# W2 products of the context in pairs across the end of attention in a decoder layer, with raw q kept in SBUF

## What was changed

The 20 jobs become 10 pairs, two jobs in one PSUM bank and with one semaphore. Five pairs stand behind f32 products (scores or context) of the tiles 60 to 62, one behind the last context and the second leaf product, two behind the last output projection, and two in the second block, at steps -1 and 0, in the place of constant products. The raw q is loaded once, a tile earlier, to a place that both blocks keep (`q_restT`), and W2 has a place of its own. The second block finds all of y but tile 63 loaded in c; the last four rows of each of its first two c's are copied from SBUF to SBUF. The stores of tile 63's y and of the last pairs are issued in the second block. `qw` is loaded in three parts, sq in six, g is made in six, the fill of six products at the head is left out, and c's hi halves are made elsewhere in the order of ScalarE.

```diff
-SQ_AT, SQ_OUT_AT, Q0_AT, W2_AT = 8, 50, 2, NT - BT - 2
+SQ_AT, SQ_OUT_AT, Q0_AT, W2_AT, RAW_AT = 8, 50, 2, NT - BT - 2, NT - BT - 1
 QBLOCKS = -(-ROWS // TOK)
-TAIL_JOBS = {TAIL: (0, 1, 2, 3), TAIL + 1: (4, 5, 6, 7), TAIL + 2: (8, 9, 10), TAIL + 3: (11, 12, 13)}
-LAST_JOBS = range(14, NJ)
-STORES = {TAIL + 1: (0, 4), TAIL + 2: (4, 8), TAIL + 3: (8, 11), NT: (11, NJ)}
-JOB_BANK = [1] * 11 + [1, 3, 4] + [1, 0, 3, 4, 1, 0]
-FILL_PRODUCTS = {"y": 6, "c": 2, "a": 6, "u": 1, "z": 2}
-GROUPS = ((0, 4), (4, L))
-TILT_AT = {1: 1, 6: 2, 11: 3, 17: 4}
-SQ_PARTS = 4
+PAIRS = NJ // 2
+BEHIND_SCORES = {TAIL: 0, TAIL + 1: 2, TAIL + 2: 4}
+BEHIND_CONTEXT = {TAIL: 1, TAIL + 1: 3, TAIL + 3: 5}
+LAST_PAIRS = (6, 7)
+FILL_PAIRS = {"a": 8, "z": 9}
+IN_ATTENTION = 2 * min(FILL_PAIRS.values())
+STORES = {TAIL + 1: (0, 4), TAIL + 2: (4, 8), TAIL + 3: (8, 10)}
+LAST_STORE = (10, IN_ATTENTION)
+FILL_PRODUCTS = {"c": 2, "u": 1}
+GROUPS = ((0, 4), (4, IN_ATTENTION * P // NQ), (IN_ATTENTION * P // NQ, L))
+TILTS = (0, 2 * NQ, TOK, 2 * TOK, 3 * TOK, 4 * TOK, ROWS)
+TILT_AT = {-2: 1, 1: 2, 6: 3, 11: 4, 17: 5}
+SQ_PARTS = (0, 2, 8, 16, 24, L)
...
+def weigh_rows(pe, cst, j, dst):
+
+    n, at = job_rows(j), j * P
+    raw, at = (cst["q0T"], at) if at < TOK else (cst["q_restT"], at - TOK)
+    for k in range(KT):
+        ins = pe.matmul(dst[0:n, :], raw[:, k, at:at + n], cst["w2"][:, k, :], start=(k == 0), stop=(k == KT - 1))
+    return ins
...
+        cst["w2"] = sb("w2", [P, KT, D])
+        cst["y_nat"] = [sb(f"y_nat{u}", [P, D]) for u in range(2)]
+        home = cst["home"] = sb("home", [P, 3, HC * TOK])
+        cst["q_restT"] = home[:, 0, 0:KT * (ROWS - TOK)].rearrange("p (k t) -> p k t", k=KT)
...
+        at_home = [cst["home"][:, n, :].rearrange("p (c t) -> p c t", t=TOK) for n in range(3)]
+        qT = at_home[0:2]
+        kT = [at_home[2], sb("kT1", [P, HC, TOK])]
...
+        def pair_ps(n):
+            bank = score_ps[:, 0, :] if n == LAST_PAIRS[-1] else proj_ps[1][:]
+            return bank.rearrange("p (j d) -> p j d", j=2)
+
+        STAGED = (0, 6, 10, IN_ATTENTION)
...
+        cst["last_stage"] = stage(*LAST_STORE)
...
+                def load_first_c():
+
+                    sp.wait_ge(y_stored[0], 16 * GB * (NT // 2))
+                    sp.wait_ge(y_stored[1], 16 * GB * (NT // 2 - 1))
+                    for b in range(2):
+                        sp.dma_start(cst["c_nat"][b][:, 0, :], y_rows[b, 0:P, :]).then_inc(c_in[b], 16)
+                        sp.dma_start(cst["c_nat"][b][0:P - GB, 1, :], y_rows[b, P:2 * P - GB, :]).then_inc(c_in[b], 16)
...
-                    if T == TAIL:
+                    if T == RAW_AT:
                         sp.wait_ge(score_done, TAIL)
                         for n in range(1, QBLOCKS):
-                            cols = slice(n * TOK, min((n + 1) * TOK, ROWS))
-                            sp.dma_start(raw_qT(n), by_rows(qT_all)[:, :, cols]).then_inc(qT_in[n], 16)
+                            lo, hi = n * TOK, min((n + 1) * TOK, ROWS)
+                            sp.dma_start(cst["q_restT"][:, :, lo - TOK:hi - TOK], by_rows(qT_all)[:, :, lo:hi])\
+                                .then_inc(qT_in[n], 16)
...
-                store_y(NT - 1)
-                store_qw(NT)
-                for u in range(2):
-                    sp.wait_ge(y_stored[u], 16 * GB * (NT // 2))
+                load_first_c()
+                sp.wait_ge(qw_stored, 16 * 4)
+                sp.wait_ge(y_done, NT)
                 for b in range(2):
-                    sp.dma_start(cst["c_nat"][b][:], y_rows[b].rearrange("(c p) d -> p c d", p=P)).then_inc(c_in[b], 16)
-                sp.wait_ge(qw_stored, 16 * 7)
+                    sp.dma_start(cst["c_nat"][b][P - GB:P, 1, :], y_nat[(NT - 1) % 2][b:P:L, :]).then_inc(c_in[b], 16)
...
+                def weigh_pair(n):
+                    if n == 0:
                         pe.wait_ge(w2_in, 16)
                         emptied(1)
-                    if j == JOB_BANK.index(3):
+                    elif n == LAST_PAIRS[-1]:
                         pe.wait_ge(sub_done, NT)
-                    if j == JOB_BANK.index(0):
-                        pe.wait_ge(gate_split, 1)
-                    same = [i for i in range(j) if JOB_BANK[i] == JOB_BANK[j]]
-                    if same:
-                        pe.wait_ge(qw_copied, same[-1] + 1)
-                    n, block = job_rows(j), j * P // TOK
-                    pe.wait_ge(qT_in[block], 16)
-                    cols = slice(j * P % TOK, j * P % TOK + n)
-                    for k in range(KT):
-                        ins = pe.matmul(job_ps(j), raw_qT(block)[:, k, cols], raw["w2"][:, k, :], start=(k == 0),
-                                        stop=(k == KT - 1))
+                    else:
+                        pe.wait_ge(qw_copied, n)
+                    pe.wait_ge(qT_in[2 * n * P // TOK], 16)
+                    for i in range(2):
+                        ins = weigh_rows(pe, cst, 2 * n + i, pair_ps(n)[:, i, :])
                     ins.then_inc(qw_done, 1)
...
-                        jobs = TAIL_JOBS[T]
                         project_v(T + 1, 0)
-                        weigh_rows(jobs[0])
                         project_v(T + 1, 1)
-                        weigh_rows(jobs[1])
                         scores(T + 1)
-                        weigh_rows(jobs[2])
+                        if T in BEHIND_SCORES:
+                            weigh_pair(BEHIND_SCORES[T])
                         project_out(T - 1)
                         if T == NT - 1:
                             fuse_leaves(0)
-                        for j in jobs[3:]:
-                            weigh_rows(j)
                         context(T)
                         if T == NT - 2:
                             fuse_gate()
+                        if T == NT - 1:
+                            fuse_leaves(1)
+                        if T in BEHIND_CONTEXT:
+                            weigh_pair(BEHIND_CONTEXT[T])
                         continue
                     q = QK + 2 + 4 * T
                     project_qk(q)
@@ -547,10 +552,9 @@
                     project_qk(q + 2)
                     scores(T + 1)
                     project_qk(q + 3)
-                fuse_leaves(1)
                 project_out(NT - 1)
-                for j in LAST_JOBS:
-                    weigh_rows(j)
+                for n in LAST_PAIRS:
+                    weigh_pair(n)
...
+                def pair_out(n):
+                    act.wait_ge(qw_done, n + 1)
+                    act.activation(stage(2 * n, 2 * n + 2), pair_ps(n), ACT.Copy).then_inc(qw_copied, 1)
...
-                        jobs = TAIL_JOBS[T]
+                        if T - 1 in BEHIND_CONTEXT:
+                            pair_out(BEHIND_CONTEXT[T - 1])
                         v_out(T + 1, 0)
-                        qw_out(jobs[0])
                         v_out(T + 1, 1)
-                        qw_out(jobs[1])
-                        qw_out(jobs[2])
+                        if T in BEHIND_SCORES:
+                            pair_out(BEHIND_SCORES[T])
                         exp(T + 1)
-                        for j in jobs[3:]:
-                            qw_out(j)
...
+                for n in (BEHIND_CONTEXT[NT - 1],) + LAST_PAIRS:
+                    pair_out(n)
...
-        qw = sb("qw", [NQ + 1, L, D])
+        qw = cst["home"][0:NQ + 1, 1:3, :].rearrange("p h (b d) -> p (h b) d", d=D)
+        late_stage = sb("late_stage", [P, NJ - IN_ATTENTION, D])
...
+                def store_late():
+                    sp.wait_ge(late_copied, len(FILL_PAIRS))
+                    full = NJ - 1
+                    sp.dma_start(qw_rows[IN_ATTENTION * P:full * P, :].rearrange("(j p) d -> p j d", p=P),
+                                 late_stage[:, 0:full - IN_ATTENTION, :]).then_inc(qw_stored, 16)
+                    sp.dma_start(qw_rows[full * P:ROWS, :], late_stage[0:job_rows(full), full - IN_ATTENTION, :])\
+                        .then_inc(qw_stored, 16)
...
+                load_sq(0)
                 load_q(0)
-                load_sq(0)
                 load_qw(0)
-                sp.dma_start(qw[NQ:NQ + 1, :, :], b_l.rearrange("(a b e) -> a b e", a=1, b=1).broadcast_to([1, L, D]))\
-                    .then_inc(bias_in, 16)
+                load_bias(0)
+                for i in range(GB):
+                    sp.dma_start(y_rows[:, NB - GB + i, :], cst["y_nat"][(NT - 1) % 2][i * L:(i + 1) * L, :])\
+                        .then_inc(y_stored[(NT - 1) % 2], 16)
                 load_q(1)
-                load_qw(1)
-                for n in range(1, QBLOCKS):
-                    load_qT(n)
...
+                load_sq(1)
+                lo, hi = LAST_STORE
+                sp.dma_start(qw_rows[lo * P:hi * P, :].rearrange("(j p) d -> p j d", p=P), cst["last_stage"])\
+                    .then_inc(qw_stored, 16)
```

(151 more changed lines are left out.)

11 lines of the change are left out of this document (removed).

## The computation

```python
x = layernorm(x + attn(x, Wq, Wkv, Wo))
# cross-attention of c = x (32, 256, 256) with q = ctx (32, 77, 256)
s = (c @ w_c + b_c)[:, :, None] + (q @ w_q + b_q)[:, None, :] + einsum('bcd,bqd,d->bcq', c, q, w_cq) + b_cq
a = softmax(s, axis=2)
c2q = einsum('bcq,bqd->bcd', a, q)
q2c = einsum('bc,bcd->bd', softmax(max(s, axis=2), axis=1), c)[:, None, :]
z = concatenate([c, c2q, c * c2q, c * q2c], -1) @ W_l.T + b_l      # W_l.T = W1, W2, W3, W4
x = layernorm(x + z)
gate = sigmoid((x @ fWq.T) @ routers.T)
x = layernorm(x + (leaf_probs(gate) @ leaf_values) @ Wout.T + Wout_b)
```

## Baseline

| | us |
|---|---|
| median of 3 runs | 1299.44 (1299.04 to 1301.64) |
| the profiled execution | 1297.11 |
| its span | 1295.3 |
| PE busy | 1255.9 (97%) |
| DVE, ACT, POOL busy | 871.6, 574.3, 423.2 |

### Profiler output for the unedited kernel

How to read it: one execution, slowest core, us unless ns; L and a number is a source line. 1 busy time by engine, 2 the same in 40 slices (tenths; PEclk the granted TensorE clock), 3 DMA queues, 4 the chain that set the end, 5 groups by cost and what they waited for, 6 DMA issues and landing times. The chain is left out here.

```text
span 1295.3 us, 43908 instructions
## 1 busy us (share of the span) xinstructions
PE 1255.9 (97%) x18840; PEld 1095.6 (85%) x18840; DVE 871.6 (67%) x2075; ACT 574.3 (44%) x1242; POOL 423.2 (33%) x413
## 2 busy tenths in 40 slices
PE   9999999999999999999999999998789999999996
PEld 7888888888888888888888888886679999999995
DVE  5566666666666666666766666665247787878886
ACT  5233332323323232332333323232278888888883
POOL 0021121211111110210211211111057888888885
PEclk9999999999999999999999999998889999999998
DMA  6011111011111101101011110003451121111111
GB/s 203 11 39 30 56 39 47 24 38 35 40 38 31 38 23 51 38 24 46 23 38 41 19 36 26 18 27 121 137 172 41 57 69 64 59 57 57 58 50 49
DMA packets 66217, 67.13 MB, mean 52 GB/s; under 512 B 11719, under 2 KB 58088, under 8 KB 66024
## 3 DMA queue, kind: packets, MB, share of 16 engines
q1 hardware_dynamic: 65736, 63.80, 16.7%
q10 hardware_dynamic: 288, 0.52, 0.1%
HBM read 44.98 MB, written 19.31 MB: 50 GB/s over the span
## 5 line engine op out<-in xcount | busy, mean ns | idle before, releaser
L837 POOL TENSOR_TENSOR prob<-prob,rowinv 128x512 f32<-128x512 f32 x64 | 67.4, 1053 | 514.8 <-DVE rowinv L697 514.8
L379 PE MATMUL proj_ps<-xT_hi,w_hi 128*128 128x512 f32 x512 | 208.5, 407 | 0.9 <-DVE qT L669 0.6
L704 DVE STREAM_TRANSPOSE probT<-prob 32x512 f32<-32x512 f32 x256 | 180.0, 703 | 40.3 <-POOL prob L837 37.7
L379 PE MATMUL proj_ps<-xT_hi,w_lo 128*128 128x512 f32 x512 | 201.0, 393 | 0.0
L379 PE MATMUL proj_ps<-xT_lo,w_hi 128*128 128x512 f32 x512 | 200.4, 391 | 0.0
L464 PE MATMUL o_ps<-wo_hi,vecT_hi 128*128 128x256 f32 x512 | 143.7, 281 | 1.3 <-DVE vecT_lo L773 1.3
L464 PE MATMUL o_ps<-wo_hi,vecT_lo 128*128 128x256 f32 x512 | 143.1, 280 | 0.0
L464 PE MATMUL o_ps<-wo_lo,vecT_hi 128*128 128x256 f32 x512 | 142.8, 279 | 0.0
L589 ACT ACTIVATE prob<-prob 128x512 f32<-128x512 f32 x64 | 40.5, 632 | 210.2 <-DVE prob L688 210.1
L683 DVE TENSOR_REDUCE rowmax<-score_ps 128x16 f32<-128x512 f32 x64 | 44.3, 692 | 120.3 <-PE score_ps L433 120.3
L623 ACT ACTIVATE vecT_hi<-vecT_ps 128x1024 fp32r<-128x1024 f32 x64 | 65.7, 1027 | 123.8 <-PE vecT_ps L448 123.8
(11 more groups left out here) (178 smaller groups left out, 3110.9 us busy)
## 6 DMA issues: line engine op xcount, KB each, us to landing
x_res<-in_x_rows_dram SPq DMA_DIRECT2D x64, 128.0 KB, 2.1
y_rows<-y_nat SPq DMA_DIRECT2D x256, 32.0 KB, 1.6
c_nat<-y_rows SPq DMA_DIRECT2D x32, 256.0 KB, 2.7
out_dram<-y SPq DMA_DIRECT2D x64, 128.0 KB, 1.8
x_cols<-in_xT_dram SPq DMA_DIRECT2D x15, 512.0 KB, 4.3
q_nat<-in_ctx_dram SPq DMA_DIRECT2D x32, 77.0 KB
q_row<-in_ctx_dram SPq DMA_DIRECT2D x19, 128.0 KB, 3.4
qw<-qw_rows SPq DMA_DIRECT2D x1, 2156.0 KB
```

The lines of the kernel that those rows point to most:

```text
L379: ins = pe.matmul(dst[:], w[:, j, k, cols], t[:, k, :], start=(m == 0), stop=(m == 5))
L704: ins = dve.transpose(probT[b * L:(b + 1) * L, :, (b % 2) * L:(b % 2 + 1) * L], prob[b * L:(b + 1) * L, :, :])
L837: pool.tensor_tensor(prob[:], prob[:], rowinv[:].unsqueeze(2).broadcast_to([P, NH, L]), ALU.mult).then_inc(prob_done, 1)
```

## Measured

New time over old: 0.9835, so faster.

| | before | changed |
|---|---|---|
| median | 1299.30 us (1299.04 to 1301.64, 4 runs) | 1278.03 us (1277.46 to 1279.91, 4 runs) |
| ratio | | 0.9835, 95% interval 0.9818 to 0.9852 |
| profiled execution | 1297.11 us | 1278.29 us |
| its span | 1295.3 us | 1276.5 us |
| PE busy | 1255.9 us | 1249.7 us |

The change makes the kernel 21.3 us faster by the medians and 18.8 us by the two spans. The 2.5 us between are differences from run to run: the profiled execution of before lies 2.2 us under its own median. The traces are therefore read for the 18.8 us.

What follows compares the result with a forecast made beforehand. TensorE was taken to bound the last attention tiles and first cross-attention steps, with the first block's end between them. Savings of 13.2 + 6.4 = 19.6 us, less 1.6 for unseen waits, gave 18: 1281.5 us, between 1276 and 1287.5.

Steps and rivals of the forecast that it cites:

- 13.2 in the last attention tiles: Last attention tiles: early raw q load, moved and uncut weighings and a filled wait, less a new wait, save net 13.2 us.
- 6.4 in the passage between the two blocks: PE's last product to first row maximum: 11.9 us becomes 0.5 eviction, 1.5 block change and 3.5 head, saving 6.4 us.
- 1.6 us of reserve: Whole kernel: 1.6 us taken off the summed saving of 19.6 us for waits not seen.
- The 6.14 us of standing and 2 us of slow products go: Tile 60: raw q loads go out one tile earlier, removing PE's 6.14 us wait and an estimated 2 us of slow products.
- Four weighings moved out of attention's products save 3.5 us: Last attention tiles: four of twenty weighings move to the passage, where PE waits anyway, saving 3.5 us.
- Six weighings no longer cut into fp32r products, 1.2 us: Last attention tiles: six weighings no longer stand between fp32r products, saving an estimated 1.2 us.
- The 1.34 us ahead of the last output projection are filled, and a new wait of 1 us comes: End of attention: a pair fills the 1.34 us wait; about 1 us of new wait comes between context 62 and its projection.
- Behind it, the saved 1.93 us wait for c is taken back by late evictions and a tilt on ScalarE: Second block: the 1.93 us wait for c goes, but late evictions and a second small tilt take about as much back.
- The road named as strongest for a slower kernel: First cross-attention steps: PE stays slow without fill products (12 us), late stores delay c (9 us): 1302 us; chance slower 0.02.

## Afterwards

### Why the prediction was right

The prediction was 1281.5 us, in a range from 1276 to 1287.5; the kernel took 1278.03 us. It built 18 us out of 13.2 in the last attention tiles and 6.4 in the passage between the two blocks, less 1.6 us of reserve; the two traces differ by 18.8 us, the medians by 21.3. Part of the close fit is luck: against the sum, attention gave 0.7 us less, the passage 1.0 more, the part behind it took back 2.2 us and not 1.6, and 1.1 us came from the code before tile 59, which is nearly the same in both.

**The main cause** is that two waits for DMA went away at which TensorE stood. The loads of the raw q went out in tile 60 and were needed at once: TensorE stood for 6.14 us. With only these loads (and those of three tree weights behind them) issued in tile 59, the stretch from the row maximum of tile 59 to the last residual sum of attention fell from 71.52 to 63.72 us: 7.8 of the 18.8 us. And the first block ended only when its last stores had landed: in the passage the kernel before took 17.13 us from the last residual sum to the first row maximum of the second block, the changed one 7.90. With the changed kernel's last q W2 store put back into the first block and waited for, it took 11.73 us, with tile 63's y sent through DRAM 10.35, and with both 12.31. So 4.4 of the passage's 9.2 us are these two waits, with some 0.5 us of products at 1.2 GHz behind them, and together with the raw q 12.2 of the 18.8 us are shown by edits. Taken out of the changed kernel instead, the early load is worth less: with the loads late again, the same stretch of attention grew by 4.5 us, so that by this count 8.9 us are shown. The other 4.8 us of the passage are read from traces alone, of before and of the kernel with both put back: 1.6 are the two jobs fewer behind the last projection (5.59 and 3.99 us from the last residual sum to the end of ScalarE's last copy), 1.2 a shorter way from there to the second block (5.60 and 4.44), where the issue of the last loads of c takes 1.41 us instead of 2.19, and 2.1 the shorter head of that block, where six fill products at a granted clock of 0.50 and a long tilt stood (5.94 and 3.88). The other 2.8 us of that stretch of attention are read from the traces too: two of the four jobs moved (1.6 us) and the filled wait (0.6 us); the rest is not traced.

Step by step (a weighing is one job of q W2 products):

- *The 6.14 us of standing and 2 us of slow products go*: right, 8.1 us predicted, 7.8 measured with that edit alone. It isn't additive with the pairs: late loads in the changed kernel cost 4.5 us, since the pairs ask for this q later (PE waits 2.66 us then).
- *Four weighings moved out of attention's products save 3.5 us*: right in kind; only the price of a job was measured. A pair behind the scores takes 1.65 us from its first product to the next projection's first (887.74 to 889.39 us), so 0.82 us a job and 3.3 us for four.
- *Six weighings no longer cut into fp32r products, 1.2 us*: wrong, about 0.1 us. With two jobs between them, two v projections took 4.71 us (from the first product to the scores), without them 3.04: 0.84 us a job, against 0.82 behind f32 products. So a switch between f32 and fp32r products cost next to nothing here. This is the one clearly mis-sized term of the attention sum.
- *The 1.34 us ahead of the last output projection are filled, and a new wait of 1 us comes*: right, the first is gone and the new wait is 0.72 us.
- To PE's last product the traces differ by 12.45 us (from the row maximum of tile 59: 76.71 to 64.26) where 13.2 were predicted. The four steps above sum to 11.8 us as measured.
- *The passage, from PE's last product to the first row maximum, saves 6.4 us*: 7.4 measured (11.94 to 4.56). The block change took 0.5 us behind ScalarE's last copy and not 1.5; the head took 3.4 us where 3.5 were predicted, and its end waits for the load of sq, not for products: the row maximum starts at 915.92 us, and the scores end at 915.08.
- *Behind it, the saved 1.93 us wait for c is taken back by late evictions and a tilt on ScalarE*: the wait for c went, but this cause is wrong. From the first row maximum of the second block to the end the kernel before took 358.4 us and the changed one 360.6, 2.2 us more; with the same code there, but the raw q loaded late, it took 355.9 us, so that the evictions and the tilt took nothing back that shows. What came back is the lower level of the clock. In the changed trace PE ran at 1.2 GHz for most of the stretch from 920 to 928 us, where the pair ahead of z's first product took 2.98 us, and 2.05 at 2.4 GHz; between the third and the fourth row maximum, 1.0 us more than in the execution with the late load; and behind the last row maximum, 1.4 us more. With the pair moved a step on, z began 3.2 us earlier in an execution in which the clock did fall.
- The road named as strongest for a slower kernel was a low clock in the first steps (12 us) and c late in each step (9 us). The clock did fall in the first steps, at 3.6 us against the execution without it; c was late in no step.

The Trainium skill, "DMA: Bandwidth & Descriptors", section "Anatomy of one DMA — SWDGE (gpsimd) path", says of transfers issued through GpSimd that their fixed cost is about 2 us, most of it the wait for the write to be confirmed rather than the setup. These transfers are SyncE's, and the trace agrees in kind: a 32 KB store of y landed 1.6 us (median) after its issue began, of which the issue itself took some 0.4. With the last q W2 store (768 KB, so that its moving is in the time) waited for, 3.75 us passed between the end of its issue and the first product of the next block, the change of block included, where without it 0.5 us passed behind ScalarE's last copy.

### What to carry to other kernels

A load that is asked for in the step that needs it cost twice on TensorE here, as a wait and then as slow products; issue it as soon as its buffer is free. At a border between two blocks, look at what the last wait of the first one is for: stores that only the second block reads can be issued there, and a few rows that are still in SBUF can be copied from it. Where a change is near the spread of the runs, cut the traces at shared marks and compare stretches: for the early load alone the ratio of the times showed 4.7 us (0.9 to 8.3), the stretch that it acts on 7.8.

### What the runs showed of the hardware

**A standstill of several microseconds that comes in some executions.** In three of the eight traces the row maximum of tile 59 came 3.5 to 6 us later than in the other five (852.4 to 852.9 against 847.1 to 848.9 us), in code that is nearly the same in all. PE stood near 750 us with nothing to wait for in the profile, for 5.12 us in one of them, and fell to 1.2 GHz behind it; in the other two it was 2.16 us, and 1.31 and 1.81. Shorter pauses, of 0.7 to 1.6 us in sum, stand at that place in four of the other five traces. PE's timeline and then the stretches of the changed kernel with its last q W2 store waited for in the first block:

```profile
750.51 0.38 PE L464 MATMUL vecT_ps<-probT,v 64*64 64x64 f32 x2 [5.12 <-issue]
```

```profile
core 0: us, PE busy (x) PEld busy (x) DVE busy (x) ACT busy (x) POOL busy (x), PEclk, DMA share, GB/s
745.00:750.00 5.00, 0.39 (x26) 0.26 (x19) 1.01 (x2) 0.00 (x0) 0.00 (x0) 1.00 0.30 43
750.00:755.00 5.00, 4.49 (x14) 3.41 (x13) 1.23 (x1) 1.62 (x2) 0.00 (x0) 0.66 0.04 12
```

The changed kernel had no such pause, and 4.87 us of busy PE from 745 to 750 us. What stops there is open.

**PE pauses inside groups of small products, with nothing to wait for.** In two of the six traces with the early load, PE paused twice within the 128 small products of a tile's scores, for 1.08 and 1.67 us in one, with "issue" as the releaser, and the stretch from tile 59 to the end of attention was 2.3 and 2.5 us longer. The first pause came before the loads of the raw q filled the queues (a DMA share of 0.26 from 864 to 866 us), and shorter ones stand at its place without these loads (0.42 us in the kernel before, 0.49 in the changed one). The second stood beside a share of 1.03 to 1.04; but the same products met a share of 0.99 to 1.04 in the other four traces too and paused there for 0.28 us at most. PE's timeline, from the changed kernel with its last q W2 pair made a step later:

```profile
863.46 1.24 PE L444 MATMUL score_ps<-kT,home 64*32 64x32 f32 x122
865.78 0.26 PE L444 MATMUL score_ps<-kT,home 64*32 64x32 f32 x6 [1.08 <-issue]
868.91 1.14 PE L444 MATMUL score_ps<-kT,home 64*32 64x32 f32 x110
871.73 0.31 PE L444 MATMUL score_ps<-kT,home 64*32 64x32 f32 x18 [1.67 <-issue]
```

The Trainium skill, "Runtime: NRT & Kernel Launch", section "Instruction fetch mechanics", says that an engine's sequencer fetches its instructions through a DMA queue of its own and that the cost of this is mostly hidden. A fetch that is not hidden would fit the second pause, but the trace does not show one that was slowed: a 16 KB instruction transfer began at 869.28 us, ahead of that pause, and took 0.93 us, as long as outside the load (0.88 us at 863.53). No run isolates the cause.

**The clock's fall is not fixed to the code.** The same instructions behind the same pauses ran at 2.4 GHz in one execution and partly at 1.2 in another: in the 9 us behind the first row maximum of the second block the granted clock was 1.00 throughout in the changed kernel with its raw q loaded late again, and fell to 0.50 in the changed kernel itself, which is the same code there. From that row maximum to the end the two differ by 4.7 us, as much as a whole term of the sum.
